# Ten of the first block's row maxima are found inside the gathering stage, and its query projections use one set of PSUM banks

## What was changed

The first ten of the sixteen maxima of the first block are found in the gathering stage: three after the projections of group 6 (each behind one projection's matmuls, on PE), three after those of group 7, and four behind the last group. They share one pair of banks, `mx_ps`, for which the second set of query banks is given up. Hence the projection of a group's queries waits until the low half of the group before has been taken from the same bank. `row_max` is now allocated and cleared ahead of the gathering stage's work. In the attention the maxima start with number 10, and all counts are lowered by ten.

```diff
+    FOUND = 10
...
+        self.row_max = [ph.sb(f"row_max{j}", [P, GROUPS, 32]) for j in range(2)]
...
+    def score_first(self, nc, m, half, out):
+
+        head, qt, side = m // GROUPS, m % GROUPS, self.SIDES[half]
+        rows = slice(side, side + 3 * DH)
+        return nc.tensor.matmul(out, self.q_stack[0][rows, head, qt * P:(qt + 1) * P],
+                                self.k_max[rows, 0, half * 512:(half + 1) * 512], start=True, stop=True)
...
-            q_ps = [[ph.ps() for m in range(2)] for j in range(2)]
+            q_ps = [ph.ps() for m in range(2)]
             k_ps = ph.ps()
             v_ps = ph.ps()
+            mx_ps = ph.ps(2)
...
-                return (q_ps[g % 2][m] if m < 2 else k_ps)[0:QKV.WIDTHS[m], :]
+                return (q_ps[m] if m < 2 else k_ps)[0:QKV.WIDTHS[m], :]
...
+                    for j in range(2):
+                        nc.gpsimd.memset(qkv.inputs.row_max[j][:, :, :], 0.0).then_inc(max_cleared, 1)
...
                     for m, width in enumerate(QKV.WIDTHS):
-                        ge(pe, low_kept, 3 * (g - 2) + m + 1 if m < 2 else 3 * (g - 1) + m + 1)
+                        ge(pe, low_kept, 3 * (g - 1) + m + 1)
...
                         last.then_inc(projected, 1)
+                        if g >= NG - 2:
+                            maximum(3 * (g - NG + 2) + m)
...
+                def maximum(m):
+
+                    if m == 0:
+                        pe.wait_ge(qkv.inputs.q_in[0][0], 96)
+                        pe.wait_ge(qkv.inputs.kmax_in[0], 96)
+                    ge(pe, maxed, m)
+                    for half in range(2):
+                        scored = qkv.inputs.score_first(nc, m, half, mx_ps[:, half * 512:(half + 1) * 512])
+                    scored.then_inc(max_scored, 1)
...
                     project(g)
+                for m in range(6, FOUND):
+                    maximum(m)
...
+                def find(m):
+                    if m == 0:
+                        dve.wait_ge(max_cleared, 2)
+                    dve.wait_ge(max_scored, m + 1)
+                    column = qkv.inputs.MAX_AT + m // GROUPS
+                    nc.vector.tensor_reduce(qkv.inputs.row_max[0][:, m % GROUPS, column:column + 1], mx_ps[:, :], AX.X,
+                                            ALU.max).then_inc(maxed, 1)
...
                     if qkv is not None and g >= 3:
                         for m in range(3):
+                            if g == NG + 2:
+                                find(3 + m)
                             keep_low(g - 3, m)
                         keep_v(g - 3)
...
+                    if qkv is not None and g == NG:
+                        for m in range(3):
+                            find(m)
+                if qkv is not None:
+                    for m in range(6, FOUND):
+                        find(m)
...
-                for j in range(2):
-                    nc.gpsimd.memset(row_max[j][:, :, :], 0.0).then_inc(s["cleared"], 1)
-                pool.wait_ge(s["cleared"], 2)
...
-                for m in range(LEAD):
+                for m in range(FOUND, LEAD):
...
-                for m in range(BLOCKS * BLOCK_MAXES):
+                for m in range(FOUND, BLOCKS * BLOCK_MAXES):
```

More of the change, by code:

```diff
@@ L907 @@
 class AttentionInputs:
+    FOUND = 10
+    MAX_AT = 20
     def __init__(self, ph, q_dram, k_dram):
@@ L978, in gathered_residual @@
             turn_ps = [ph.ps() for j in range(2)]
-            q_ps = [[ph.ps() for m in range(2)] for j in range(2)]
+            q_ps = [ph.ps() for m in range(2)]
             k_ps = ph.ps()
             v_ps = ph.ps()
+            mx_ps = ph.ps(2)
+            max_cleared, max_scored, maxed = (ph.sem(n) for n in ("max_cleared", "max_scored", "maxed"))
+            FOUND = qkv.inputs.FOUND
             (xhat_done, turned, high, low, projected, v_projected, high_kept, low_kept, v_kept, v_cleared,
@@ L1262, in softmax_attention @@
     LEAD = 2 * BLOCK_MAXES
-    MAX_AT = 20
+    MAX_AT, FOUND = inputs.MAX_AT, inputs.FOUND
     BATCH_EXPS = 2 * NKV * BLOCK_EXPS
@@ L1276, in softmax_attention @@
         probs = [ph.sb(f"probs{j}", [P, QU]) for j in range(16)]
-        row_max = [ph.sb(f"row_max{j}", [P, QT, 32]) for j in range(2)]
+        row_max = inputs.row_max
         max_half = [ph.sb(f"max_half{j}", [P, P], F16) for j in range(2)]
@@ L1287, in softmax_attention @@
         o_out = [ph.sem(f"o_out{j}") for j in range(2)]
-        s = {n: ph.sem(n) for n in ("cleared", "pads", "v_in", "max_scored", "maxed", "turned", "max_rounded",
+        s = {n: ph.sem(n) for n in ("pads", "v_in", "max_scored", "maxed", "turned", "max_rounded",
                                     "scored", "expd", "weighted0", "weighted1", "o_kept")}
@@ L1363, in after_maxima @@
                     if h == 1 and b + 1 < B:
-                        sp.wait_ge(s["maxed"], (n + 1) * BLOCK_MAXES)
+                        sp.wait_ge(s["maxed"], (n + 1) * BLOCK_MAXES - FOUND)
                         inputs.load_k(sp, k_max, kmax_in, b + 1, kv)
@@ L1386, in maximum @@
                     if half == 0:
-                        if at == 0:
+                        if at == 0 or m == FOUND:
                             pe.wait_ge(q_in[h][kv], (b + 1) * 96)
@@ L1391, in maximum @@
                             ge(pe, s["turned"], n - 1)
-                        ge(pe, s["maxed"], m - 1)
+                        ge(pe, s["maxed"], m - 1 - FOUND)
                     nc.tensor.matmul(mx_ps[m % 2][:, half * 512:(half + 1) * 512],
@@ L1398, in turn_maxima @@
                 def turn_maxima(n):
-                    pe.wait_ge(s["maxed"], (n + 1) * BLOCK_MAXES)
+                    pe.wait_ge(s["maxed"], (n + 1) * BLOCK_MAXES - FOUND)
                     if n < 2:
-                        pe.wait_ge(s["cleared"], 2)
                         ge(pe, s["o_kept"], n)
@@ L1505, in _ @@
             def _(dve):
-                dve.wait_ge(s["cleared"], 2)
-                for m in range(BLOCKS * BLOCK_MAXES):
+                for m in range(FOUND, BLOCKS * BLOCK_MAXES):
                     n, at = m // BLOCK_MAXES, m % BLOCK_MAXES
-                    dve.wait_ge(s["max_scored"], 2 * m + 2)
+                    dve.wait_ge(s["max_scored"], 2 * (m - FOUND) + 2)
                     column = MAX_AT + at // QT
```

## The computation

```python
q = x @ Wq + bq
k = x @ Wk + bk
v = x @ Wv + bv
q = q.reshape(B, N, NUM_HEADS, HEAD_DIM).transpose(0, 2, 1, 3)
...
scores = jnp.einsum('bghnd,bhsd->bghns', q, k)
attn = jax.nn.softmax(scores / SCALE, axis=-1)
out = jnp.einsum('bghns,bhsd->bghnd', attn, v)
...
x = x + _layernorm(_L0_ffn_ref(...))
x = x + _layernorm(_L1_attn_ref(_layernorm(x, axis=-1), ...))
```

## Baseline

| | before |
|---|---|
| median of three runs | 1954.13 us (1952.39 to 1955.27) |
| the profiled execution's own time | 1951.72 us |
| its span | 1950.0 us |
| mean granted TensorE clock | 0.914 |
| busy PE / DVE / ACT / POOL | 1635.3 / 1434.2 / 1093.4 / 422.8 us |
| reduces of the maxima, L1511 | 512, 582.3 us busy |
| exponentials, L1494 | 1024, 549.7 us busy |

### One profiled run, no edit

The page is one execution under the profiler, slowest core; times in us unless marked ns, Lnnn a source line. Parts: engine busy times, 40 slices in busy tenths (PEclk is TensorE's granted clock), DMA queues, the critical chain, the costliest instruction groups (busy, mean ns, idle before and its releaser), DMA issues. The chain is left out here.

```text
span 1950.0 us, 42092 instructions
## 1 busy us (share of the span) xinstructions
PE 1635.3 (84%) x15122; PEld 939.9 (48%) x15122; DVE 1434.2 (74%) x2776; ACT 1093.4 (56%) x2216; POOL 422.8 (22%) x545
## 2 busy tenths in 40 slices
PE   3987569989999993667999999999997857999950
PEld 2775359966666661221222222222223647977730
DVE  5776877744444446869999999999982877756657
ACT  1444535533333333524999999999996454544422
POOL 3000236612222122220000000000000125844432
PEclk9998769999999996876999999999998957999975
DMA  6700025521111114431121121121003203544445
GB/s 248 283 1 6 1 74 173 172 69 58 58 61 58 61 39 147 117 94 51 36 63 45 39 63 45 39 62 37 18 18 127 87 1 95 141 130 126 126 139 167
DMA packets 113091, 164.47 MB, mean 84 GB/s; under 512 B 20278, under 2 KB 89788, under 8 KB 110588
## 3 DMA queue, kind: packets, MB, share of 16 engines
q1 hardware_dynamic: 97372, 117.85, 20.6%
q0 software_dynamic: 15520, 43.93, 6.0%
HBM read 89.07 MB, written 72.37 MB: 83 GB/s over the span
## 5 line engine op out<-in xcount | busy, mean ns | idle before, releaser
L1511 DVE TENSOR_REDUCE sa_row_max<-psum 128x1 f32<-128x1024 f32 x512 | 582.3, 1212 | 11.8 <-PE psum L1393 11.8
L1494 ACT ACTIVATE sa_probs<-psum 128x512 f32<-128x512 f32 x1024 | 549.7, 597 | 37.2 <-PE psum L1444 27.8
L1424 PE MATMUL psum<-sa_probs,sa_v_now 128*32 128x256 f32 (+1 forms) x3840 | 321.2, 406 | 0.1
L1393 PE MATMUL psum<-v_k_max,v_q_stack 48*128 48x512 f16 x1024 | 301.1, 398 | 24.1 <-DVE sa_row_max L1511 16.2
L1444 PE MATMUL psum<-v_q_stack,sa_k_main 49*128 49x512 f16 x1024 | 309.7, 384 | 1.7 <-ACT sa_probs L1494 1.2
L1988 PE MATMUL psum<-m0w_all,m0fx_xt_high 128*128 x568 | 192.8, 381 | 0.6 <-DVE m0fx_xt_low L1920 0.6
L1444 PEld LDWEIGHTS psum<-v_q_stack,sa_k_main 49*128 49x128 f16 x1024 | 64.7, 94 | 221.8 <-ACT sa_probs L1494 210.0
L1424 PEld LDWEIGHTS psum<-sa_probs,sa_v_now 128*32 128x32 f32 x3840 | 75.7, 108 | 189.5 <-issue 99.7
L1934 DVE TENSOR_TENSOR m0fx_ht_low<-psum,m0fx_ht_high 128x512 f16<-128x512 f32 x71 | 49.1, 692 | 134.4 <-ACT m0fx_ht_high L1902 134.4
L1317 POOL TENSOR_SCALAR sa_max_half<-sa_o_sb 128x128 f16<-128x128 f32 x32 | 9.2, 288 | 552.8 <-ACT sa_o_sb L1485 552.8
L1896 ACT ACTIVATE m0fx_gate<-psum 128x512 f32<-128x512 f32 x71 | 42.4, 597 | 152.5 <-PE psum L1988 152.5
(11 more groups left out here) (355 smaller groups left out, 3376.3 us busy)
## 6 DMA issues: line engine op xcount, KB each, us to landing
x_rows<-la_blank SPq DMA_DIRECT2D x18, 1032.0 KB, 8.8
v_q_stack<-q_scratch SPq DMA_DIRECT2D x192, 64.0 KB, 2.5
m0s_all<-x_rows SPq DMA_DIRECT2D x71, 129.0 KB, 2.1
m1fx_x_in<-x_rows SPq DMA_DIRECT2D x71, 129.0 KB, 2.2
m0fs_stage<-in_up SPq DMA_DIRECT2D x16, 512.0 KB, 4.2
m0g_got<-y_rows SPq DMA_DIRECT2D x32, 256.0 KB, 4.0
o_scratch<-sa_o_sb POOLq DMA_DIRECT2D x32, 256.0 KB, 2.5
wo_o_in<-o_scratch SPq DMA_DIRECT2D x32, 256.0 KB, 3.5
```

The lines of the kernel that those rows point to most:

```text
L1393: nc.tensor.matmul(mx_ps[m % 2][:, half * 512:(half + 1) * 512], q_stack[h][side:side + ROWS, head, qt * P:(qt + 1) * P], k_max[side:side ...
L1424: last = nc.tensor.matmul(o_ps[32 * g:32 * g + 32, cols], v_now[:, kt, kv, :], probs[(GROUPS * step + g) % 16][:, cols], start=(kt == 0), ...
L1494: nc.scalar.activation(probs[at % 16][:, :], st_ps[bank_of(at)][:, :], ACT.Exp, scale=0.25 / (QK_SCALE * QK_SCALE)).then_inc(s["expd"], 1)
L1511: nc.vector.tensor_reduce(row_max[n % 2][:, at % QT, column:column + 1], mx_ps[m % 2][:, :], AX.X, ALU.max).then_inc(s["maxed"], 1)
```

## Measured

Change in run time: +0.68%.

The changed kernel took 1968.40 us (median of ten runs, 1959.75 to 1971.87) beside 1954.00 us for the kernel before in the same rounds (1948.37 to 1959.46): a ratio of 1.0068, 95% interval 1.0050 to 1.0085, some 13 us slower. In a second set of runs it was 1963.37 us beside 1953.00 us, 1.0058 (1.0045 to 1.0071), some 11 us slower. The profiled execution took 1961.77 us, its span is 1960.1 us, 10.1 us above the span before.

A forecast was written before the change was run, and what follows sets the result against it. The lead of maxima and the DMA queue were taken to bind the attention's start together, so the saving gains about nothing; 3.5 + 2.3 + 2 + 1 - 0.4 - 0.5 = +7.9 us. Predicted 1961.5 us, range 1957 to 1966.

The forecast's parts named there:

- the cost of giving up the second set of query banks: Gathering stage: PE starts projections behind the first low half, 1.9 us later a group, mostly idle time; 0 to 4 us, 1 likely.
- The queue hides the saving: Attention start: ten maxima fewer take 11.4 us of VectorE off a lead the DMA queue holds up anyway; about nothing gained.
- Work ahead of the barrier: End of the gathering stage: the added maxima delay the barrier, behind which the queue's chain starts; 3.5, 2.3 and 2 us.
- Three maxima in group 6: Gathering stage, group 6: they lengthen PE's way to the last turns, on which VectorE waited 4.64 us; about 3.5 us added.
- the three in group 7: Gathering stage, group 7: each low half waits behind a find; about 2.3 us more until the last stores.
- the four at the end: Behind the last group: matmul, reduce, matmul on one pair of banks, 1.75 us each; some 2 us beyond the stores' landing.
- two moved memsets: Attention start: two memsets moved away from ahead of the pads give 0.4 us.
- an easier first block: First block of the attention: less crowded, perhaps 0.5 us gained.
- The strongest way to the other side: Attention start: faster or overlapping loads leave the lead of maxima alone binding; 11.4 us saved against some 8 added, 1950.5 us.

## Afterwards

### Why the time came out above the forecast range

The forecast was 1961.5 us, 7.4 us above the time before (its terms added up to 7.9 us), with a range up to 1966 us. Measured were 1968.40 us, some 13 us more than before by the ratio (11 us in a second set of runs). The direction and the reason for it held; one term of the sum, the cost of giving up the second set of query banks, was far too small: 1 us was reckoned, and alone it cost 5.5 us.

**The main cause.** The change saves 11.4 us of VectorE where VectorE didn't set the end, and pays for it on the path that does. The start of the attention is a chain behind the barrier: clearing the pads, 7.06 us; 48 loads issued by the sync queue one after the other, 23 us; the first block's maxima put behind them; the first score. In the trace the chain starts 9.1 us later than before (the memset at 873.68 instead of 864.59 us) and takes the same time (37.2 us to the first exponential instead of 37.0). The ten maxima left the lead of reduces, and the first score's wait for that queue grew from 0.5 to 11.6 us. All that was lost ahead of the barrier moved the whole chain: the first exponential came 9.28 us later in the trace. With the first block's maxima put into the queue behind a quarter of the loads, and nothing else altered, the changed kernel took 1951.34 us, 3.1 us less than the kernel before, and its stretch from the first memset to the first exponential fell from 37.22 to 25.88 us; the same move in the kernel before gave nothing (ratio 1.0003, 0.9994 to 1.0012). The Trainium skill ("Perfetto Trace Analysis", section "What 'DMA-bound' means") counts the issuing engine's sequencer among the things that bind, recognised by a track that is solid with DMA issues; the trace agrees, with eight runs of six issues each between 880.77 and 904.17 us and no gap over 0.4 us, while the DMA engines were busy 0.36 of the time from 880 to 900 us.

**Point by point.**

- *The queue hides the saving.* It was forecast that about nothing of the 11.4 us would be gained, since the queue of loads ends together with the lead of maxima. That held: 11.1 us more of waiting for the DMA of the maxima.
- *Work ahead of the barrier.* Three maxima in group 6 were put at 3.5 us, the three in group 7 at 2.3 us, the four at the end at 2 us, less 0.9 us for two moved memsets and an easier first block: 6.9 us. A kernel with the maxima moved but two sets of query banks kept up to group 5 was 6.9 us slower than before (interval 4.3 to 9.6 us); that the two figures agree to the tenth is luck, with an interval so wide. In the trace of the changed kernel, where the last groups' share of the banks is contained, the delay grows by 2.84 us to the lowering of the last turned tiles (5.17 us late, the group before 2.33 us), by 2.17 us to the last store's issue and by 2.2 us to the barrier, the last reduce ending at 873.3 us, 0.3 us ahead of the first memset behind it. The first block gained nothing of the 0.5 us granted it; the stretch from the first exponential to the copy of its output was 0.4 us longer.
- *The single set of banks: the step that failed.* It was reckoned at 1 us, 0 to 4 at most, "mostly in idle time". One set alone, with no maximum moved, cost 5.5 us (interval 3.5 to 7.6 us). The idle time of PE was real, 4.4 us a group, but it was read only where VectorE fills a period of 12.92 us. The single bank closes a loop: projection, turn, high half, low half, and the low half of the group before that frees the bank. The loop takes 13.3 to 13.5 us with TensorE partly at 1.2 GHz (mean granted clock 0.75 in the last of these steps). In the middle groups it adds at most some 0.6 us each. In the last two, where VectorE has no more tiles to add, the steps had fallen to 11.90 and 10.12 us (11.91 and 11.45 us in a second trace of the same stage), and with one set they were 13.52 and 12.00 us. The first of these two differences goes with the clock: in one trace with a single set, at a granted clock of 0.86 in place of 0.75, that step took 12.00 us, next to nothing more than with two sets. The forecast took the surplus in the steady period and never asked what the shorter periods at the end would become. The Trainium skill ("Perfetto Trace Analysis", section "Matmuls") says that independent groups of matmuls should rotate through different PSUM banks, so that one is emptied while the next is computed; the trace agrees, with ScalarE waiting 0.84 to 1.48 us for the turns in each of groups 3 to 6 of the eight (0 to 7), where it had not waited before.
- *The strongest way to the other side*, a lead of maxima that alone sets the first exponential, didn't come about, but it is the right description of the changed kernel with the maxima put early, behind a quarter of the loads: the time named for that case was 1950.5 us, and that kernel took 1951.34 us.

With the terms mended the sum is 5.5 + 6.9 = 12.4 us. The traces show 10 us, the medians 13 and 11 us. This split rests on medians; single traces don't show it. From the lowering of the first group's turned tiles to the first memset behind the barrier the kernel before took 98.0 us, one set of banks alone 103.2 us, the moved maxima with two sets up to group 5 107.6 us and the whole change 107.3 us. The third of these executions had a mean granted clock of 0.64 in the step to the last group, against 0.87 in the whole change, and took 14.35 us for it against 12.96 us.

The profiled executions, at 1961.77 and 1961.49 us, lie at the short end of the changed kernel's; six of its ten timed ones in the first set took 1968 to 1972 us, one of five in the second 1967.5 us, and the rest of the difference may lie there. Most of the long ones have a lower mean granted clock (0.906 or 0.907 in five of the six, against 0.913 in the profiled one). Filling PE's 11 us of idle time ahead of the first score with matmuls did not remove them (four of six runs above 1965 us), nor did it raise the clock there; with the maxima put early none of ten runs was above 1954 us. Their cause is open.

### What to carry to other kernels

Before work is moved ahead of a barrier, follow every chain behind the barrier to the point where they meet, and look above all at the sync queue: if a queue of loads ends together with the engine that is to be relieved, relieving it gains nothing until the queue's order is mended, here by putting the one transfer that the next work needs ahead of the loads that it doesn't. And when a double buffer is given up, compare the length of the new loop with the shortest period of the stage, those of its drain included, and not with the idle time of the steady one.

### What the runs showed of the hardware

- In the kernel with PE's wait filled, ten microseconds of back-to-back matmuls of 48 rows, 0.43 us apart, went by with TensorE's granted clock at 1.2 GHz throughout. In the three traces compared it stayed there through the lead of maxima and rose some microseconds behind the first scores, after the matmuls that weigh the values (128 rows, float32) had begun: at about 908 us before the change (first of them at 905.9), at about 918 us after (915.2), at about 921 us with the wait filled (917.3).
- A DMA of the sync queue took about 0.46 us to issue, whether it moved 32 or 64 KB (six in 2.74 and 2.76 us); with one slower run of six (3.49 us) 48 of them took 23.4 us in the changed kernel.
- With a single set of query banks the step to the group before the last took 13.5 us where the mean granted TensorE clock in it was 0.75, and 12.00 us where it was 0.86; with two sets it took 11.9 us at 0.71 and at 0.76.
